# Three reorderings at the seams of a two-layer transformer kernel

### What is the reference?

```python
x = L0_attn_x                                   # (4, 512, 256), float32
x = x + linear_attention(layernorm(x), ...)     # gated, 8 heads, chunks of 128 tokens; norm over heads, silu gate, @ Wo
x = x + experts0(layernorm(x), ...)             # 8 experts of 256, all computed, weighted by a "golden" router
x = x + rotary_attention(layernorm(x), ...)     # rms_norm inside, 16 heads of 16, causal, + bo + residual
x = x + experts1(layernorm(x), ...)             # 16 experts of 176, top 4 in 2 of 4 groups, + 2 shared experts
return x
# an expert stage: h = silu(x @ gate) * (x @ up);  y = sum over experts of weight * (h @ down)
```

### What does the change do?

In the vector program of the first attention the residual sum of the first half is put in front of the low part of y's second half. In the first expert stage (`HT > 1`) VectorE takes the moments of both halves and then normalises both; the last expert stage keeps its order. In the last expert stage (`HT == 1`) the gate product of chunk `ahead` goes ahead of TensorE's wait for the routing weights, and the up product of that chunk goes where the gate product stood. No instruction is added or taken away.

```diff
@@ linear_attention, vector @@
         gated(1)
         rest(0)
         scaled(1)
+        added(dve, 0)
         rest(1)
-        added(dve, 0)
@@ experts @@
+    by_half = HT > 1
...
@@ experts, vector @@
         moments(0)
         add_second(dve, 1)
-        normalised(0)
-        moments(1)
+        if by_half:
+            moments(1)
+            normalised(0)
+        else:
+            normalised(0)
+            moments(1)
         normalised(1)
         rest(0)
         rest(1)
@@ experts, tensor @@
-        by_half = HT > 1
...
         for c in range(1, ahead):
             up(c)
+        if not by_half:
+            product(ahead, "gate_psum")
         pe.wait_ge(s["wx"], 1)
         for i in range(tiles):
             last = pe.transpose(bank(7)[0:WR, :].bitcast(bf16)[:, i * P:(i + 1) * P], wx[:, i, :], conb[:, M_ID:M_ID + P])
         last.then_inc(s["wT_psum"], 1)
-        product(ahead, "gate_psum")
+        product(ahead, "gate_psum" if by_half else "up_psum")
         pe.wait_ge(s["wT"], 1)
         spread(0)
         spread(1)
-        product(ahead, "up_psum")
+        if by_half:
+            product(ahead, "up_psum")
```

### Where does the old version spend its time?

How to read it: one execution, slowest core, us unless ns; L and a number is a source line. 1 busy time by engine, 2 the same in 40 slices (tenths; PEclk the granted TensorE clock), 3 DMA queues, 4 the chain that set the end, 5 groups by cost and what they waited for, 6 DMA issues and landing times.

```text
span 254.2 us, 4692 instructions; the slowest of 8 cores (251.9 to 254.2 us)
## 1 busy us (share of the span) xinstructions
PE 234.5 (92%) x1686; PEld 186.5 (73%) x1686; DVE 180.7 (71%) x443; ACT 127.2 (50%) x251; POOL 123.6 (49%) x137
## 2 busy tenths in 40 slices
PE   7598998799999999999899999989979989999994
PEld 2577865487787888889378545655738979999993
DVE  2879777667895758555868787882576989965472
ACT  2479963252435344437151357857425466666341
POOL 7318860202998444449600368205514079998200
PEclk9799999999999999999999999999999999999999
DMA  6999400970033241427600000000049405660001
GB/s 143 285 319 295 159 3 0 274 233 3 0 86 102 63 124 64 125 62 170 204 0 0 3 0 1 4 0 4 0 140 259 160 1 143 177 163 19 3 0 41
DMA packets 10166, 24.35 MB, mean 96 GB/s; under 512 B 1824, under 2 KB 3360, under 8 KB 10016
## 3 DMA queue, kind: packets, MB, share of 16 engines
q1 hardware_dynamic: 10144, 24.07, 32.5%
HBM read 23.80 MB, written 0.26 MB: 95 GB/s over the span
## 4 chain that ended last, share of the span: by engine, by line
PE 62%; DVE 20%; POOL 7%; ACT 5%; issue 3%; DMA 2%; SPq 0%; DVEq 0%; ACTq 0%
PE psum L71 14%; PE psum L72 13%; PE psum L73 13%; PE psum L80 3%; PE psum L1423 3%; POOL ring_lo L164 2%; PE psum L1461 2%; PE psum L1447 2%; DMA x<-in_x 2%; DVE psum L1272 2%; PE psum L527 2%; PE psum L800 2%; POOL l_w_lo L117 2%; DVE x_gat L732 1%; PE psum L1450 1%
## 5 line engine op out<-in xcount | busy, mean ns | idle before, releaser
L164 POOL TENSOR_TENSOR ring_lo<-ring_raw,ring_hi 128x128 fp32r<-128x128 f32 (+2 forms) x96 | 88.0, 950 | 59.7 <-ACT ring_hi L158 26.5
L71 PE MATMUL psum<-x_xT_hi,ring_hi 128*128 128x256 f32 (+1 forms) x166 | 56.8, 342 | 0.4 <-POOL ring_lo L164 0.4
L72 PE MATMUL psum<-x_xT_lo,ring_hi 128*128 128x256 f32 (+1 forms) x166 | 53.5, 323 | 0.0
L73 PE MATMUL psum<-x_xT_hi,ring_lo 128*128 128x256 f32 (+1 forms) x166 | 53.5, 322 | 0.0
L756 DVE TENSOR_TENSOR x_h_lo<-x_h,x_h_hi 128x256 fp32r<-128x256 f32 (+1 forms) x41 | 42.1, 1027 | 1.6 <-ACT x_h_hi L681 1.6
L663 ACT ACTIVATE x_sil<-psum 128x256 f32<-128x256 f32 (+1 forms) x41 | 18.9, 466 | 44.6 <-PE psum L73 44.5
L732 DVE TENSOR_TENSOR x_gat<-psum,x_sil 128x256 f32<-128x256 f32 (+1 forms) x41 | 21.5, 525 | 24.0 <-PE psum L73 23.3
L158 ACT ACTIVATE ring_hi<-ring_raw 128x768 fp32r<-128x768 f32 x41 | 33.6, 838 | 5.0 <-DMA ring_raw<-in_f 5.0
L71 PEld LDWEIGHTS psum<-x_xT_hi,ring_hi 128*128 128x128 f32 x166 | 31.5, 190 | 3.2 <-POOL ring_lo L164 0.7
L73 PEld LDWEIGHTS psum<-x_xT_hi,ring_lo 128*128 128x128 f32 x166 | 31.2, 188 | 2.8
L72 PEld LDWEIGHTS psum<-x_xT_lo,ring_hi 128*128 128x128 f32 x166 | 31.4, 189 | 2.3
(11 more groups left out here) (307 smaller groups left out, 413.7 us busy)
## 6 DMA issues: line engine op xcount, KB each, us to landing
ring_raw<-in_f SPq DMA_DIRECT2D x41, 384.0 KB, 4.7
l_rope<-in_rope SPq DMA_DIRECT2D x1, 1092.5 KB, 10.7
e_sel<-in_sel SPq DMA_DIRECT2D x1, 800.0 KB, 12.8
l_w_raw<-in_w SPq DMA_DIRECT2D x1, 768.0 KB, 5.5
con<-in_con SPq DMA_DIRECT2D x1, 528.5 KB, 7.7
x<-in_x SPq DMA_DIRECT2D x2, 256.0 KB, 4.2
a_w_raw<-in_w SPq DMA_DIRECT2D x1, 512.0 KB, 7.5
e_sel<-in_sel SPq DMA_DIRECT2D x1, 512.0 KB, 8.4
```

The source lines that it names most:

```text
L71: pe.matmul(out, w_hi, x_hi, start=first, stop=False, skip_group_check=True)
L72: pe.matmul(out, w_hi, x_lo, start=False, stop=False, skip_group_check=True)
L73: return pe.matmul(out, w_lo, x_hi, start=False, stop=last, skip_group_check=True)
L164: last = pool.tensor_tensor(self.of(c).lo[:, part], self.of(c).raw[:, part], self.of(c).hi[:, part].bitcast(f32), ALU.subtract)
```

### How fast was the old version?

| | |
|---|---|
| time, median of 3 runs | 256.55 us (256.22 to 257.5) |
| time of the profiled execution | 256.54 us |
| its span, slowest core | 254.2 us (other cores 251.9 to 254.2) |
| granted TensorE clock, mean of a core | 0.990 to 0.999 |
| TensorE busy | 234.5 us, 92% |
| VectorE busy | 180.7 us, 71% |
| ScalarE busy | 127.2 us, 50% |
| GpSimd busy | 123.6 us, 49% |
| chain that ended last | TensorE 62%, VectorE 20%, GpSimd 7%, ScalarE 5% |
| last product of the first half's projection | ends at 39.91 us |
| the second half's moments in the first expert stage | 44.86 to 46.09 us |
| four transposes of one half | issued in 0.44 us |

### What was expected?

TensorE, kept nearly full, bounds the kernel, so shifts at stage starts reach the end unchanged. Shifts of about 0.05, +0.1 and 0 us, summed as +0.1 to +0.2 on 256.55, gave 256.7 us, 8 in 10 between 255.9 and 257.5.

### Did it help?

About level: a run takes 0.41% more time than it did.

The changed kernel takes 257.76 us (median of 20 runs) against 256.45 us of the kernel before (20 runs beside it): ratio 1.0041, 95% interval 1.0029 to 1.0053, so about 1.1 us slower by the ratio (the medians differ by 1.3 us). One run of 282.71 us, in which the four cores of one half of the chip had a mean granted clock of 0.81 to 0.86, is left out of the ratio, as are two such runs of the kernel before (280.29 and 280.82 us) beside the experiments. The profiled execution took 257.25 us, its slowest core a span of 255.1 us.

A forecast was written before the change was run, and what follows sets the result against it.

The forecast's parts named there:

- The chance it gave most weight: Whole kernel: a time within 0.5% of the kernel before, chance 0.87.
- Residual sum in front of the low part of y: First attention, VectorE: the 0.68 us sum fits the 0.70 us idle before the low part; gain 0, cost about 0.05 us.
- Gate product in front of the wait for the routing weights: Last expert stage, TensorE: fills 0.78 us idle; fourth spread stays at VectorE's release, idle grows to about 0.9 us; net 0.
- Both moments, then both rows: First expert norm: second rows ready 0.4 us earlier, first rows 1.3 us later, fillers eat the gain; net +0.1 us.
- the strongest way to slower: TensorE idles about 2.2 us before first transposes; clock at 1.2 GHz for four microseconds would lose two: 258.6 us.

### Why was the prediction wrong?

The prediction was 256.7 us, no measurable change, with 257.5 us as the upper end; measured were 257.76 us. The chance it gave most weight, within 0.5%, did hold (0.41%), but the time lay outside its range.

**The main cause.** The new order of the first expert norm keeps TensorE idle for 1.97 us before the first half's transposes (0.71 us before the change), and after that idle the granted clock falls from 2.4 to 1.2 GHz on a part of the cores: four of eight in the trace, each at 0.83 of full clock over 43 to 53 us, against 1.00 on all eight cores before. From the last filler pair of the attention to the folding of the router's logits such a core takes 12.83 to 13.31 us instead of 11.61. The kernel's time is that of its slowest core: in the trace two cores that fell (spans of 255.1 us) set it, against 254.2 us for the slowest core before. With the new norm order alone the kernel took 257.87 us (ratio 1.0053); with the two other edits alone 256.56 us (0.9999). Filler products are products that nobody reads, issued where TensorE would idle. With the whole change but all twelve filler products of this norm moved ahead of the first transposes, so that the idle is filled and VectorE's order is the same, no core fell there and it took 256.16 us, 0.14% less than the kernel before.

Step by step:

- **Residual sum in front of the low part of y: gain 0, cost 0 to 0.1 us. Right.** The sum takes 0.69 us, in a wait of 0.70 us, and the low part starts 0.80 us behind TensorE's last filler pair of the attention both before and after (40.55 - 39.75 and 40.58 - 39.78). The first half's moments come 0.7 us earlier (0.5 forecast) and gain nothing, since the second sum still waits for the projection: 0.62 us idle ahead of it.
- **Gate product in front of the wait for the routing weights: net 0. Right.** It fills the 0.78 us, and the fourth spread still comes 2.41 us behind the transposes (2.42 before), released by VectorE. The idle time behind them was forecast at 0.9 us in one place and came as 0.48 and 0.38 us in two.
- **Both moments, then both rows: +0.1 us at the second transposes. Right only for cores whose clock holds.** There they start 8.29 us behind that filler pair instead of 8.23, because six fillers still have to be issued first: 46.69 to 47.98 us, 1.29 us, with 1.3 forecast. Even the 0.06 us is mostly gone at the router's products: 11.62 to 11.64 us against 11.60 to 11.62. That the rows themselves are ready 0.4 us earlier is right too: with those six fillers left out the second transposes came 0.4 us earlier.
- **The failed step: the clock fall, named as the strongest way to slower and left out of the sum.** The prediction saw an idle of about 2.2 us ahead of the first transposes (its own rows give 46.35 - (45.00 - 0.71) = 2.06 us; measured 1.97), and priced a fall at 2 us, 258.6 us in all, but its sum has nothing for it, without a reason, and it gave slower 8 in 100. What it should have asked is what the fillers still cover: before the change the first half's six, 1.47 us long, stood ahead of this wait and left 0.71 us of it idle. They still run at once behind the projection, as the steps that release them stay early, so the whole 1.26 us by which the first rows come later was added to the idle. The measured price is 1.2 to 1.7 us on a core that falls, and 1.1 us for the kernel by the ratio (1.3 us by the medians).

Of this the Trainium skill, page "TensorE: Matmul & The Clock Gate", Part 1, says that "the default state is throttled, and activity releases the throttle"; the traces agree, in that filling the idle with products nobody reads held the clock at 1.00 on all eight cores. The same part of the Trainium skill says that one kernel can show different numbers of slow products in different runs, by the phase in which its start meets the monitor. The traces fit that: the same idle of 1.97 us was followed by a fall on four cores and not on the other four. No run here shows which phase decides.

**What a fall costs depends on what stands in the low stretch behind it.** The kernel before without the six fillers of the first half falls too (five of eight cores, idle 2.11 us), yet took 256.61 us, ratio 1.0008 (0.9994 to 1.0021): there the low stretch began on fillers that had waiting time to spare, and a fallen core lost only 0.45 to 0.60 us. In the changed kernel TensorE has no waiting time left between the two transposes, and loses 1.2 to 1.7 us. The Trainium skill, page "TensorE: Matmul & The Clock Gate", Terms, prices time at the low clock at the part of the clock that is missing. With the measured mean clock of 0.83 over 10 us that is an estimate of 1.7 us; the trace agrees as an upper end, as the most that a core of the changed kernel lost is 13.31 - 11.61 = 1.70 us. I then held that the block of six fillers ahead of the second transposes made the fall dear. With that block left out, the kernel took 258.02 us (ratio 1.0057) with six of eight cores fallen, at 0.9 to 1.9 us each: the block costs 0.4 us where the clock holds, but is not what makes the fall dear. Within that run, at the same 0.83, the core whose low stretch took in a wait of 0.67 us lost 0.87 us, and the three whose low stretch held a wait of only 0.21 us lost 1.36 to 1.47 us. What makes a fall cheap in these traces is waiting time inside the low stretch.

### What carries over to other kernels?

A reordering that saves a wait on one engine can lengthen one wait of another: compare TensorE's longest unbroken idle before and after, not the sum of its idle time, and where fillers keep its clock, see which steps release them and move them with the wait they cover. When a change leaves a longer unbroken idle ahead of dense products, give the fall of the clock the weight of a likely case, and read the granted clock of every core in that stretch, since the slowest core sets the time. A product moved into an idle slot gains nothing if the next release belongs to another engine: the idle time reappears there.

### What did the runs show of the hardware that was not expected?

- An idle of 1.97 to 2.12 us ahead of the first transposes was followed by a fall of the granted clock to 0.50, on 4 of 8 (changed kernel), 3 of 8 (norm order alone), 5 of 8 (first fillers left out) and 6 of 8 cores (second fillers left out), one trace each. Before the change, idles of 0.92 us (ahead of the second projection) and 0.71 us (ahead of the first transposes) were followed by a fall on none of eight.
- The fall comes behind the idle, in the work: on the four cores of the changed kernel 0.4 to 1.2 us after TensorE works again. On core 6 it works from 46.29 us, the clock still reads 1.00 up to 47 us, and it is 0.50 from 48 to 50 us, while TensorE is 100% busy. The two cores on which it fell soonest (0.4 and 0.6 us) lost 1.7 us each, the other two 1.2 us.
- With the six second fillers left out, TensorE idles another 0.67 us between the two transposes, and on two of the six fallen cores the low stretch was longer (0.66 and 0.69 over 10 us instead of 0.83). That the one causes the other is not shown.
